# Mixing stage: log-sigmoid parts, norm squares and root on ScalarE, key factor in two products, bonus and weighted q on GpSimd

**Profiler page.** One profiled execution on the slowest core, in us unless ns is written; L12 is line 12 of the kernel. 1 busy time (PEld: TensorE's weight loads), 2 busy tenths in 40 slices (PEclk: granted clock), 3 DMA queues, 4 the chain that ended last, 5 costly groups with the idle time before them and its releaser, 6 DMA issues. The chain is left out here.

```text
span 1564.1 us, 19229 instructions
## 1 busy us (share of the span) xinstructions
PE 1166.5 (75%) x5948; PEld 890.9 (57%) x5948; DVE 1241.0 (79%) x2137; ACT 412.8 (26%) x713; POOL 849.2 (54%) x634
## 2 busy tenths in 40 slices
PE   8999958878745677667775372588988889889885
PEld 6888845555521222222221261488988889889884
DVE  3666665799985999999998787498898888888862
ACT  2333313555550000000000231334333333343330
POOL 0000000122137999999998663577777677677661
PEclk9999968989887999999999575699889889888897
DMA  3232220101015211222200312255545545455432
GB/s 101 82 89 85 82 74 7 41 34 67 34 60 96 41 21 20 40 40 40 41 7 9 99 64 105 94 182 167 174 130 161 165 144 161 142 166 158 124 100 68
DMA packets 131982, 137.47 MB, mean 88 GB/s; under 512 B 56292, under 2 KB 116328, under 8 KB 131816
## 3 DMA queue, kind: packets, MB, share of 16 engines
q1 hardware_dynamic: 114408, 122.85, 25.5%
q0 software_dynamic: 8832, 12.06, 4.3%
q10 hardware_dynamic: 8704, 2.10, 0.9%
HBM read 113.65 MB, written 25.43 MB: 89 GB/s over the span
## 5 line engine op out<-in xcount | busy, mean ns | idle before, releaser
L1623 POOL TENSOR_TENSOR ffn_w<-raw,ffn_w 128x2048 fp32r<-128x2048 f32 x45 | 242.7, 5394 | 77.3 <-ACT ffn_w L1718 76.9
L1682 PE MATMUL ps_ffn<-ffn_xT,ffn_w 128*128 128x256 f32 x2208 | 278.4, 286 | 5.8 <-DVE ffn_hid_f L1767 4.4
L1682 PEld LDWEIGHTS ps_ffn<-ffn_xT,ffn_w 128*128 128x128 f32 x2208 | 272.1, 195 | 6.4 <-DVE ffn_hid_f L1767 4.6
L1693 PE MATMUL ps_ffn<-ffn_w,ffn_hid 128*128 128x256 f32 x1104 | 184.0, 343 | 78.2 <-issue 76.1
L1693 PEld LDWEIGHTS ps_ffn<-ffn_w,ffn_hid 128*128 128x128 f32 x1104 | 179.9, 253 | 82.2 <-issue 82.2
L1000 PE MATMUL ps_scan<-scan_outer,ident 128*128 128x512 f32 x256 | 140.9, 633 | 100.7 <-DVE scan_outer L1012 100.7
L1030 DVE TENSOR_TENSOR scan_prod<-ps_scan,scan_vec 128x1024 f32<-128x1024 f32 x128 | 155.3, 1213 | 6.6 <-PE ps_scan L1000 6.6
L1773 DVE TENSOR_TENSOR ffn_hid<-ffn_hid_f,ffn_hid 128x512 fp32r<-128x512 f32 x92 | 157.3, 1710 | 3.2
L1000 PEld LDWEIGHTS ps_scan<-scan_outer,ident 128*128 128x128 f32 x256 | 43.0, 193 | 188.4 <-DVE scan_outer L1012 182.9
L1729 ACT ACTIVATE ffn_silu<-ps_ffn 128x512 f32<-128x512 f32 x92 | 54.9, 597 | 348.9 <-PE ps_ffn L1682 348.9
L997 PE MATMUL ps_scan<-scan_kv,ident 128*128 128x512 f32 x256 | 139.5, 627 | 3.2 <-POOL scan_kv L954 0.4
(11 more groups left out here) (287 smaller groups left out, 2084.2 us busy)
## 6 DMA issues: line engine op xcount, KB each, us to landing
raw<-in_w SPq DMA_DIRECT2D x69, 1024.0 KB, 5.3
scan_vec<-scan_rows SPq DMA_DIRECT2D x28, 320.0 KB, 7.0
tok_xT_in<-in_xT SPq DMA_DIRECT2D x32, 256.0 KB, 2.8
tok_x_in<-in_x SPq DMA_DIRECT2D x32, 256.0 KB, 2.7
scan_rows<-mix_scan SPq DMA_DIRECT2D x8, 768.0 KB, 3.6
scan_rows<-mix_v_raw SPq DMA_DIRECT2D x8, 256.0 KB, 2.1
scan_rows<-mix_scan SPq DMA_DIRECT2D x8, 256.0 KB, 2.2
y_rows<-scan_y ACTq DMA_DIRECT2D x32, 64.0 KB, 4.7
```

Source lines behind the costliest of these rows:

```text
L1623: pool.tensor_tensor(parts[n][:, par, LO], raw[n][:], parts[n][:, par, HI], ALU.subtract).then_inc(lo_done[n], 1)
L1682: last = pe.matmul(ps_up[:, g % 2, f % GF, m * NT:(m + 1) * NT], w[:, par, a, k, f * P:(f + 1) * P], xT[:, par, b, k, :], start=(k == 0 an ...
L1693: last = pe.matmul(ps_y[:, t, :], hid[:, a, f, t * P:(t + 1) * P], w2[:, par, b, f, :], start=(f == 0 and q == 0), stop=(f == FC - 1 and q ...
```

**Timings so far.**

- time, median of 3 runs: 1569.24 us (1565.71 to 1571.25)
- profiled execution, span: 1564.1 us
- its busy time, whole span: PE 1166.5, DVE 1241.0, ACT 412.8, POOL 849.2 us
- window 349 to 377 us, about one turn: PE 22.86, DVE 25.53, ACT 16.17, POOL 6.90 us of 28.00
- window 432 to 466 us, last turn and drain: PE 15.97, DVE 27.95, ACT 21.99, POOL 12.07 us of 34.00
- GpSimd's first product of slices 0 to 7 (L566): 294.01, 321.55, 349.10, 376.53, 404.06, 431.10, 453.88, 471.40 us

**Computes.**

```python
r = xrg @ Wr.T; k = xk @ Wk.T; v = xv @ Wv.T
w = -softplus(-(time_decay + tanh(xwa @ decay_w1.T) @ decay_w2)) - 0.5
kk = k + tanh(xk @ kkk_w1.T) @ kkk_w2
kk = kk / maximum(norm(kk, per head), 1e-12)
a  = sigmoid(time_aaaaa + xwa @ aaa_w1.T @ aaa_w2)
ma = sigmoid(time_misc_a + xwa @ ma_w1.T @ ma_w2)
k  = k * ma + k * a * (1.0 - ma)
mk = sigmoid(time_misc_k + xk @ mk_w1.T @ mk_w2)
k  = k * exp(w * mk)
b  = -kk * a
...
rk = (r * k * time_faaaa).sum(per head)
y  = y + rk * v          # the bonus, after the recurrence
```

**Patch.**

- The projections go to other banks: the decay logits and the logits of mk share one PSUM bank (`ps_mm`) and those of a and ma the other (`ps_za`).
- ScalarE takes |z| and max(-z, 0) of the decay logits straight from PSUM (Abs, Relu), in place of a copy; VectorE's absolute value and minimum go. The log-sigmoid is then ls - max(-z, 0).
- a and ma are kept as 1 - a and 1 - ma (sigmoid of the negated logits). The key factor becomes ((1 - ma)(1 - a) - 1) k, with the sign taken back later: two products on VectorE where there were three.
- The squares for the norm are made on ScalarE (Square). The inverse root starts there as exp(-0.5 ln ss), and VectorE adds one Newton round, in place of a bit trick and three rounds.
- The norm's scaling of kk and b move behind the scaled key in `wide_3`.
- The weighted q and the bonus are made on GpSimd; the bonus stands between the second and the third of its products, and the third waits for the new semaphore `b_ready`.

The diff, without the declarations of buffers and semaphores:

```diff
...
@@ -559,19 +561,37 @@
             for w in range(2):
                 pool.memset(tri[0:T, w, T:P], 0.0).then_inc(tri_set, 1)
 
+            heads = lambda ap: ap.rearrange("p t (h j) -> p t h j", j=HS)
+
+            def weigh_q(s, half, par):
+
+                pool.wait_ge(rg_read, ST * (s + 1))
+                wait(pool, rk_ready, s)
+                pool.tensor_tensor(t0[:], q_raw[:, par], faaaa[:].unsqueeze(1).to_broadcast([P, ST, E]),
+                                   ALU.mult).then_inc(qf_ready, 1)
+
             def products(s, half, par):
 
                 pool.wait_ge(k3_ready, s + 1)
                 wait(pool, scan_out[par], STORE * half)
                 pool.tensor_tensor(scan[:, par, :, SCAN_Q, :], q_raw[:, par], cum[:, 0], ALU.mult)
                 pool.tensor_tensor(scan[:, par, :, SCAN_K, :], k2[:], cum[:, 1], ALU.mult)
+                pool.wait_ge(rk_ready, s + 1)
+                pool.tensor_tensor(c.bonus[:, bass.ds(ST * s, ST), :].rearrange("p t (h j) -> p t h j", j=HS),
+                                   heads(v_raw[:, par]),
+                                   rk[:].rearrange("p (t h) -> p t h", t=ST).unsqueeze(3).to_broadcast([P, ST, HEADS, HS]),
+                                   ALU.mult).then_inc(wide_done, 1)
+                pool.wait_ge(b_ready, s + 1)
                 pool.tensor_tensor(scan[:, par, :, SCAN_B, :], b_raw[:], cum[:, 1], ALU.mult)
                 pool.tensor_tensor(scan[:, par, :, SCAN_A, :], kk[:, par], cum[:, 2], ALU.mult).then_inc(scan_ready, 1)
 
+            pool.wait_ge(w_in, 16 * len(MIX_WEIGHTS))
             for s in range(2):
+                weigh_q(s, 0, s)
                 products(s, 0, s)
             with pool.Fori(1, SLICES // 2) as i:
                 for par in range(2):
+                    weigh_q(2 * i + par, i, par)
                     products(2 * i + par, i, par)
 
         @block.tensor
@@ -581,7 +601,7 @@
                 pe.wait_ge(z_read, ST * (s + 1))
                 for w in range(2):
                     for t in range(ST):
-                        last = pe.matmul(ps_cum[w][:, t, :], tri[:, w, :], za_sig[:, par, t, 0, :], start=True, stop=True)
+                        last = pe.matmul(ps_cum[w][:, t, :], tri[:, w, :], dec_mk[:, par, t, 0, :], start=True, stop=True)
                 last.then_inc(cum_done, 1)
 
             def chan(s, half, par):
@@ -636,8 +656,8 @@
                         wait(pe, kk_ready, s)
                     pe.matmul(ps_kkk[:, t * E:(t + 1) * E], hid_b[0:64, tok], w_b2[0:64, 0:E], start=True, stop=True).then_inc(kkk_done, 1)
                     wait(pe, z_read, j)
-                    pe.matmul(ps_za[:, :], hid_a[:, tok], w_a2[:, 0:2 * E], start=True, stop=True)
-                    pe.matmul(ps_mm[:, 0:E], hid_a[:, tok], w_a2[:, 2 * E:3 * E], start=True, stop=True)
+                    pe.matmul(ps_za[:, :], hid_a[:, tok], w_a2[:, E:3 * E], start=True, stop=True)
+                    pe.matmul(ps_mm[:, 0:E], hid_a[:, tok], w_a2[:, 0:E], start=True, stop=True)
                     pe.matmul(ps_mm[:, E:2 * E], hid_b[0:64, tok], w_b2[0:64, E:2 * E], start=True, stop=True).then_inc(z_done, 1)
 
             def turn(s, half, par, has_prev=True, has_next=True):
@@ -687,43 +707,54 @@
                     act.copy(k_raw[:, par, t, :], ps_kv[:, 0:E])
                     act.copy(v_raw[:, par, t, :], ps_kv[:, E:2 * E]).then_inc(kv_read, 1)
                     act.wait_ge(z_done, j + 1)
-                    act.copy(zd[:, par, t, :], ps_za[:, 0:E])
-                    act.activation(za_sig[:, par, t].rearrange("p m e -> p (m e)"), ps_za, ACT.Sigmoid, bias=0.0)
-                    act.activation(mam_k[:, par, t].rearrange("p m e -> p (m e)"), ps_mm, ACT.Sigmoid, bias=0.0).then_inc(z_read, 1)
-
-            def sig_az(s):
-                act.wait_ge(az_ready, s + 1)
-                act.activation(az[:], az[:], ACT.Sigmoid, bias=0.0).then_inc(act_link, 1)
+                    act.activation(az[:, par, t, :], ps_mm[:, 0:E], ACT.Abs, bias=0.0)
+                    act.activation(neg[:, par, t, :], ps_mm[:, 0:E], ACT.Relu, scale=-1.0, bias=0.0)
+                    act.activation(not_ama[:, par, t].rearrange("p m e -> p (m e)"), ps_za, ACT.Sigmoid, scale=-1.0, bias=0.0)
+                    act.activation(dec_mk[:, par, t].rearrange("p m e -> p (m e)"), ps_mm, ACT.Sigmoid, bias=0.0).then_inc(z_read, 1)
+
+            def sig_az(s, par):
+                act.wait_ge(z_read, ST * (s + 1))
+                act.activation(az[:, par], az[:, par], ACT.Sigmoid, bias=0.0).then_inc(act_link, 1)
+
+            def squares(s, par):
+                act.wait_ge(kk_ready, s + 1)
+                wait(act, ss_ready, s)
+                act.activation(sq[:], kk[:, par], ACT.Square, bias=0.0).then_inc(sq_ready, 1)
 
             def copy_sums(s):
                 act.wait_ge(cum_done, s + 1)
+                wait(act, decay_ready, s)
                 for w in range(2):
                     last = act.copy(sums[:, w], ps_cum[w])
                 last.then_inc(cum_read, 1)
 
-            def wide(s):
+            def wide(s, par):
                 chain.done += 1
                 act.wait_ge(act_link, chain.turns + chain.done)
-                act.activation(ls[:], az[:], ACT.Ln, bias=0.0).then_inc(ls_ready, 1)
+                act.activation(ls[:], az[:, par], ACT.Ln, bias=0.0).then_inc(ls_ready, 1)
+                act.wait_ge(ss_ready, s + 1)
+                chain(act.activation(ln_ss[:], ss[:], ACT.Ln, bias=0.0))
 
                 act.wait_ge(cum_read, s + 1)
                 wait(act, scan_ready, s)
                 act.activation(cum[:, 0], sums[:, 0], ACT.Exp, scale=-RATE, bias=0.0)
                 act.activation(cum[:, 1], sums[:, 0], ACT.Exp, scale=RATE, bias=0.0)
                 act.activation(cum[:, 2], sums[:, 1], ACT.Exp, scale=-RATE, bias=0.0)
+                act.activation(rn[:], ln_ss[:], ACT.Exp, scale=-0.5, bias=0.0)
                 act.wait_ge(wm_ready, s + 1)
                 act.activation(wm[:], wm[:], ACT.Exp, bias=0.0).then_inc(decay_ready, 1)
 
             def turn(s, half, par, has_prev=True, has_next=True):
                 if has_prev:
-                    sig_az(s - 1)
+                    sig_az(s - 1, 1 - par)
                 tiles(s, half, par)
                 if has_prev:
                     copy_sums(s - 1)
                 if has_next:
                     lows(s + 1)
                 if has_prev:
-                    wide(s - 1)
+                    wide(s - 1, 1 - par)
+                squares(s, par)
                 if has_next:
                     hiddens(s + 1)
 
@@ -732,12 +763,12 @@
                 hiddens(0)
 
             def last():
-                sig_az(SLICES - 1)
+                sig_az(SLICES - 1, 1)
                 copy_sums(SLICES - 1)
-                wide(SLICES - 1)
+                wide(SLICES - 1, 1)
 
             act.wait_ge(w_in, 16 * len(MIX_WEIGHTS))
-            slices(act, first, turn, last, chain, 2)
+            slices(act, first, turn, last, chain, 4)
 
         @block.vector
         def _(dve):
@@ -776,52 +807,39 @@
                 wait(dve, scan_ready, s - 1)
                 dve.tensor_tensor(kk[:, par], ps_kkk.rearrange("p (t e) -> p t e", t=ST), k_raw[:, par], ALU.add).then_inc(kk_ready, 1)
 
-            def log_sigmoid(s, par):
-
+            def wide_1(s, par):
+                not_a, not_ma = not_ama[:, par, :, 0, :], not_ama[:, par, :, 1, :]
                 dve.wait_ge(z_read, ST * (s + 1))
-                dve.scalar_tensor_tensor(out=az[:], in0=zd[:, par], scalar=-1.0, in1=zd[:, par],
-                                         op0=ALU.mult, op1=ALU.max).then_inc(az_ready, 1)
-                dve.tensor_scalar(mn[:], zd[:, par], 0.0, None, ALU.min)
-
-            def wide_1(s, par):
-                a, ma = za_sig[:, par, :, 1, :], mam_k[:, par, :, 0, :]
-                dve.wait_ge(kk_ready, s + 1)
-
-                chain(dve.tensor_tensor(t0[:], kk[:, par], kk[:, par], ALU.mult))
-                chain(dve.tensor_reduce(per_head(ss), heads(t0[:]), AX_X, ALU.add))
-                chain(dve.tensor_scalar(ss[:], ss[:], TINY, None, ALU.max))
-                inverse_sqrt(dve, chain, rn[:], rt[:], ss[:])
+                chain(dve.tensor_tensor(t1[:], not_ma, not_a, ALU.mult))
+                dve.wait_ge(sq_ready, s + 1)
+                chain(dve.tensor_reduce(per_head(ss), heads(sq[:]), AX_X, ALU.add))
+                dve.tensor_scalar(ss[:], ss[:], TINY, None, ALU.max).then_inc(ss_ready, 1)
+                wait(dve, scan_ready, s)
+                chain(dve.scalar_tensor_tensor(out=k2[:], in0=t1[:], scalar=1.0, in1=k_raw[:, par],
+                                               op0=ALU.subtract, op1=ALU.mult))
+
+            def wide_2(s, par):
+                dve.wait_ge(ls_ready, s + 1)
+
+                chain(dve.tensor_tensor(ls[:], ls[:], neg[:, par], ALU.subtract))
```

(58 more changed lines are left out.)

**Estimate beforehand.** The prediction took a ring of waits through GpSimd's products, ScalarE's copies, TensorE and VectorE to bound each mixing turn. From 1569.2 us, +9 for six gated turns and -3 for the drain gave about 1575 us, range 1566 to 1582.

**Outcome.** The edit cost 0.81% of the run time.

| | before | with the change |
|---|---|---|
| time, median of 8 runs each | 1570.35 us (1565.71 to 1575.87) | 1583.8 us (1576.12 to 1588.55) |
| ratio, 95% interval | | 1.0081 (1.0060 to 1.0101) |
| span of the profiled execution | 1564.1 us | 1583.7 us |
| mixing, from its first memset on GpSimd to the first of the recurrence | 252.5 us | 266.7 us |
| VectorE / GpSimd busy, whole span | 1241.0 / 849.2 us | 1208.7 / 860.0 us |

Slower by 0.8%, 13.5 us. VectorE is relieved by 32 us, and the time goes up. The mixing alone is 14.2 us longer in the profiled executions (237.45 to 504.16 us, before 229.83 to 482.29 us), which is as much as the medians differ by. The spans of these two executions are 19.6 us apart; the other 5.4 us lie in stages that the change doesn't touch, and these took between 1305 and 1317 us in the six traced executions of this case.

The account below looks back on a forecast made before the run.

Parts of the forecast that it names:

- a ring: Steady mixing turn, 27.5 us: GpSimd's products, ScalarE's copies, TensorE's second tile, mixes, key scaling; first product to released copy 6.67 us.
- the weighted q: VectorE's work in each mixing turn: the only removed operation standing in the closed loop of waits, 0.68 us taken off.
- a later product is passed on to the turn in full: Gated turns: TensorE already waits for the copies, 1.4 us in 6 turns, so later products lengthen turns; 1.5 us each.
- The fifth product: GpSimd in each mixing turn: the bonus joins the four products and adds about 1.7 us, like the others.
- b's delay: GpSimd's product with b waits for VectorE's sum, Newton round and two wide products: 0.5 us counted, up to 0.9.
- The wide operations ahead of b: VectorE's two wide products before b: under GpSimd's traffic such an operation takes 1.75 us instead of 0.69.
- The way named for a better end: GpSimd's products take 1.26 us with VectorE quieter, five cost what four did, drain's gain leaves 1564 us.
- The drain: Slice 6's first product to slice 7's, 17.5 us before: 4.5 us off, 1.7 us on for the fifth product, net -3.

**Why the prediction was right in direction and wrong in size.**

The forecast was about 1575 us, 6 us slower, in a range of 1566 to 1582 us. The kernel took 1583.8 us, 13.5 us slower than before.

The main cause of the 13.5 us: the change puts b, which GpSimd's products need, behind the scaled key, and ahead of it a Newton round of four small operations on VectorE, three of which end only when one of GpSimd's instructions ends. GpSimd stands idle 1.8 us per slice, the next tiles are released 8.8 us after GpSimd's first product instead of 6.7, TensorE waits 2.2 us per turn instead of 0.2, and in four of six turns its clock falls to 1.2 GHz in the tile behind that wait, which costs 1.7 us more. With the root and b put back into VectorE's idle time, and all the rest of the change kept, the kernel took 1562.9 us against 1570.7 us before the change and 1583.8 us with it (the mixing explains 2.7 of these 7.8 us against the kernel before). With the Newton round alone left out it took 1571.3 us, no different from before.

Point by point, where a gated turn is one of the six whose copies wait for GpSimd's products:

- The prediction read the turn as a ring, from GpSimd's products over ScalarE's copies, TensorE and VectorE's mixes back to the key, which VectorE's load does not close. That was right. VectorE's busy time fell by 32 us, and it waits longer, up to 5.9 us a turn ahead of the first mix. Its busy share of 25.5 us in 28 looked like the limit and was not. Of what was taken off VectorE only the weighted q was said to stand in the ring, and was priced at 0.7 us per turn; 0.87 us came back there.
- That a later product is passed on to the turn in full, and nothing more, is the step that failed: the forecast had no term for TensorE's clock. It was 1.5 us per gated turn, 9 us for six; measured were 1.2 us in the turns where the clock held and 2.9 to 4.0 us where it fell, 15.2 us in all. Four matmuls that nobody reads, put into TensorE's wait, kept the clock and took 6.7 us of that back (the kernel 1577.8 us). The six turns then took 8.4 us more than before, close to the 9 us of the forecast.
- That closeness is luck, for the terms were off. The fifth product was priced at 1.7 us and b's delay at 0.5 (up to 0.9) us, 2.2 us together, and the copies were released 2.1 us later. But the bonus takes 1.05 us and lies in the time in which GpSimd has to wait for b anyway (it also holds one operation of the Newton round for 0.8 us), b is late by another 1.8 us, and the other four products are 0.7 us shorter in sum.
- The wide operations ahead of b were to be slowed by GpSimd (1.75 us for 0.69); they took 0.69 us, because GpSimd was idle, waiting for them. The small ones were slowed: the round took 3.0 us, where its four operations need 0.9 us when GpSimd rests.
- The way named for a better end, products of 1.26 us, came true in part: the second product took 1.26 us (1.71 before), the last two 1.3 to 1.7 us. The ring did not keep its length, since b was not there. With b made earlier the five products took 6.7 us from start to end, and the four before had taken 6.4.
- The drain, in which the last slice runs alone, was forecast at -3 us net. The step to the last slice fell by 4.2 us (forecast 4.5), the way from there to the recurrence grew by 2.8 us (forecast 1.7): net -1.5 us.

The sum over the mixing, from the traces: 6.7 us clock, 5.3 us from the Newton round's delay without the clock (the six turns took 168.3 us with the four unread matmuls, 163.0 us without the round), 3.1 us for what is left of the longer ring (163.0 for 159.9 us), -1.5 us from the drain, and 0.6 us ahead of the first product (64.7 for 64.2 us): 14.2 us, as measured. One execution of each kernel was traced; the times of the change spread from 1576 to 1589 us, and how often the clock falls in the other executions is not shown.

**What to carry to other kernels.**

Work that is moved off the busiest engine is worth what the ring of waits gives back, and the order matters more than the load: put what the next engine needs where the relieved engine is idle, not behind the signal that starts that engine. A chain of small dependent operations should not run beside a stream of GpSimd's instructions, for each link can cost a whole one of those. And a wait that is added ahead of TensorE has to be priced with TensorE's clock, at both levels: the four matmuls of a group took 1.03 us at 2.4 GHz and 1.91 us at 1.2 GHz here.

**What the runs showed of the hardware.**

- VectorE's small operations on 128x32 elements took 0.54, 1.19 and 0.97 us beside GpSimd's products and 0.19 us when GpSimd rested, each ending with the product; a reduction over 128x512 (L835) took 0.69 us beside such a product, as it does alone. The page "SBUF — State Buffer" of the Trainium skill (its list of terms, "shared port pair") says that VectorE and GpSimd lock the pair for a whole instruction and that the loser is blocked; the three operations agree with that.
- A product of 128x512 on GpSimd took 1.26 us with VectorE idle (the last two products of the last slice) and up to 1.78 us beside VectorE's wide operations. The second product of a slice took 1.71 us before and 1.26 us with the change, in which VectorE's small operations wait for it, without any change to the product.
- Waits of TensorE of 2.20 and 2.24 us ended with different clocks in the next tile, and where the clock fell it did so 0.4 to 1.2 us after TensorE had started again. The runs don't show what decides between them.
